# Feed-forward stage of a two-layer network: three f32 products against f32r products of high and low halves

## The diff under test

The inputs and weights of the feed-forward products are split into a high half (an f32r copy, by ScalarE) and a low half (f32 minus high, by VectorE for the inputs, GpSimd for the weights). Each f32 matmul becomes three f32r matmuls: high x high, high x low, low x high. The second input is mixed in pieces of 128x512. VectorE's subtraction for the first context chunk of layer 1 (`zl0`) moves behind the feed-forward. The norm's weight and bias rows (`lnw`, `lnb`) and one quarter of an expert's down weights (`w2_q3`) get other places, and the third and fourth quarter of the first expert's down weights are loaded after layer 1's self attention instead of with the first two. Some semaphores are merged (left out below).

```diff
-        lnw, lnb = rowx[:, 0, :], rowx[:, 1, :]
+        lnw, lnb = cK[:, :], mask8[:, :].bitcast(f32)
...
-        sb("unused_a", [P, 2 * HEADS * N], f32, mid)
+        wff_hi = sb("wff_hi", [P, 3, KT, D], f32r, mid)
...
-        w2_q3 = sb("w2_q3", [P, CT4, D], f32, mid)
...
+        ff = ExitStack()
+        sb("ff_pad", [P, B * D], f32, ff)
+        ff_hi = sb("ff_hi", [P, 3, KT, T], f32r, ff)
+        sb("ff_between", [P, 4 * KT * D], f32, ff)
+        wff_lo = sb("wff_lo", [P, 3, KT, D], f32r, ff)
+        ff_lo = sb("ff_lo", [P, 3, KT, T], f32r, ff)
+        ff.close()
...
+        w2_q3 = sb("w2_q3", [P, CT4, D], f32, ring)
...
-            sp.wait_ge(s["st_ready"], B * CT)
+            sp.wait_ge(s["k_out"], B * CT)
             sp.dma_start(lnw, row(a["L0_xattn_ln_o_w"])).then_inc(xc["wo_in"], 16)
+            sp.wait_ge(s["mbias"], B)
             sp.dma_start(lnb, row(a["L0_xattn_ln_o_b"])).then_inc(xc["wo_in"], 16)
...
-            sp.wait_ge(fs["mix"], 4 * KT)
+            sp.wait_ge(fs["mix"], 3 * KT)
...
-            def down_weights(e):
-                for q in range(KT):
+            def down_weights(e, quarters=range(KT)):
+                for q in quarters:
...
-            down_weights(0)
+            down_weights(0, (0, 1))
             sp.wait_ge(ms["y_pe"], 2 * per["y_pe"])
+            down_weights(0, (2, 3))
             up_weights(1)
...
+            for n in range(3):
+                pool.wait_ge(fs["w_hi"], n + 1)
+                if n == 1:
+                    pool.wait_ge(fs["prev"], 1)
+                pool.tensor_tensor(wff_lo[:, n], wffT[:, n], wff_hi[:, n].bitcast(f32), ALU.subtract).then_inc(fs["w_lo"], 1)
...
+                if layer == 0:
+                    act.wait_ge(fs["w_in"], 80)
+                    feed_forward_high(0)
...
                 turned(0)
+                if layer == 0:
+                    feed_forward_high(1)
+                    feed_forward_high(2)
...
+            def feed_forward_high(n):
+                act.activation(wff_hi[:, n], wffT[:, n], ACT.Copy).then_inc(fs["w_hi"], 1)
...
-            def before(n, half):
+            def pair_of(t, k, half):
+                return t[:, k, 2 * half * N:2 * (half + 1) * N].rearrange("p (b n) -> p b n", b=2)
+            def receptance(half):
                 act.wait_ge(ln["zt"], B + 2 * half + 2)
-                for k in range(KT):
-                    act.activation((xr, xk)[n][:, k, 2 * half * N:2 * (half + 1) * N].rearrange("p (b n) -> p b n", b=2), zT[:, k, 2 * half:2 * half + 2, 0:N],
-                                   ACT.Copy, scale=omu[:, n, k:k + 1]).then_inc(fs["prev"], 1)
+                for k in range(KT + 1):
+                    if k < KT:
+                        act.activation(pair_of(xr, k, half), zT[:, k, 2 * half:2 * half + 2, 0:N], ACT.Copy, scale=omu[:, 0, k:k + 1]).then_inc(fs["prev"], 1)
+                    if k:
+                        act.wait_ge(fs["mix"], half * KT + k)
+                        act.activation(pair_of(ff_hi[:, 0], k - 1, half), pair_of(xr, k - 1, half), ACT.Copy).then_inc(fs["x_hi"], 1)
             act.wait_ge(fs["om"], 1)
-            layer_norm(1, 4, after=lambda b: before(0, 0) if b == 1 else None)
-            before(0, 1)
-            before(1, 0)
-            before(1, 1)
+            layer_norm(1, 4, after=lambda b: receptance(0) if b == 1 else None)
+            receptance(1)
+            for k in range(KT):
+                act.activation(xk[:, k, :].rearrange("p (b n) -> p b n", b=B), zT[:, k, :, 0:N], ACT.Copy, scale=omu[:, 1, k:k + 1]).then_inc(fs["prev"], 1)
+            act.wait_ge(fs["mix"], 3 * KT)
+            act.activation(ff_hi[:, 1], xk, ACT.Copy).then_inc(fs["x_hi"], 1)
             for b in range(B):
                 act.wait_ge(fs["r_pe"], b + 1)
                 act.activation(rgate[:, b, :], bank(b), ACT.Sigmoid).then_inc(fs["r_out"], 1)
             for n in range(KT):
                 act.wait_ge(fs["k_pe"], n + 1)
                 act.activation(kact[:, n, :], bank(4 + n), ACT.Relu).then_inc(fs["k_relu"], 1)
+                act.wait_ge(fs["k_out"], n + 1)
+                act.activation(ff_hi[:, 2, n, :], kact[:, n, :], ACT.Copy).then_inc(fs["x_hi"], 1)
...
-            for i, (n, half) in enumerate(((0, 0), (0, 1), (1, 0), (1, 1))):
+            for half in (0, 1):
+                cols = slice(2 * half * N, 2 * (half + 1) * N)
                 for k in range(KT):
-                    to = (xr, xk)[n][:, k, 2 * half * N:2 * (half + 1) * N].rearrange("p (b n) -> p b n", b=2)
-                    dve.wait_ge(fs["prev"], i * KT + k + 1)
-                    dve.scalar_tensor_tensor(to, zT[:, k, 2 * half:2 * half + 2, 1:N + 1], mu[:, n, k:k + 1], to, ALU.mult, ALU.add).then_inc(fs["mix"], 1)
+                    to = xr[:, k, cols].rearrange("p (b n) -> p b n", b=2)
+                    dve.wait_ge(fs["prev"], half * KT + k + 1)
+                    dve.scalar_tensor_tensor(to, zT[:, k, 2 * half:2 * half + 2, 1:N + 1], mu[:, 0, k:k + 1], to, ALU.mult, ALU.add).then_inc(fs["mix"], 1)
+                dve.wait_ge(fs["x_hi"], (half + 1) * KT)
+                dve.tensor_tensor(ff_lo[:, 0, :, cols], xr[:, :, cols], ff_hi[:, 0, :, cols].bitcast(f32), ALU.subtract).then_inc(fs["x_lo"], 1)
+            for k in range(KT):
+                to = xk[:, k, :].rearrange("p (b n) -> p b n", b=B)
+                dve.wait_ge(fs["prev"], 2 * KT + k + 1)
+                dve.scalar_tensor_tensor(to, zT[:, k, :, 1:N + 1], mu[:, 1, k:k + 1], to, ALU.mult, ALU.add).then_inc(fs["mix"], 1)
+            dve.wait_ge(fs["x_hi"], 2 * KT + 1)
+            dve.tensor_tensor(ff_lo[:, 1], xk, ff_hi[:, 1].bitcast(f32), ALU.subtract).then_inc(fs["x_lo"], 1)
             for n in range(KT):
                 dve.wait_ge(fs["k_relu"], n + 1)
                 dve.tensor_tensor(kact[:, n, :], kact[:, n, :], kact[:, n, :], ALU.mult).then_inc(fs["k_out"], 1)
-            dve.wait_ge(*later("zh_ready", 1))
-            dve.tensor_tensor(zl0[:, :, :], xT0[:, :, :], zh0[:, :, :].bitcast(f32), ALU.subtract).then_inc(xc["zl_ready"], 1)
+                dve.wait_ge(fs["x_hi"], 2 * KT + 1 + n + 1)
+                dve.tensor_tensor(ff_lo[:, 2, n, :], kact[:, n, :], ff_hi[:, 2, n, :].bitcast(f32), ALU.subtract).then_inc(fs["x_lo"], 1)
             dve.wait_ge(fs["r_out"], B)
 
             def gated(b):
@@ -1417,6 +1457,8 @@
                 dve.tensor_tensor(x[:, b, :], x[:, b, :], rgate[:, b, :], ALU.add).then_inc(fs["x_ff"], 1)
             residual_norm(2, gated)
             s = xs[1]
+            dve.wait_ge(*later("zh_ready", 1))
...
             norm_turn(1, range(B), 4)
-            for b in range(B):
+            def by_tokens(n, b, k, start):
+                toks = slice(b * N, (b + 1) * N)
+                pe.matmul(bank(b), ff_hi[:, n, k, toks], wff_hi[:, n, k, :], start=start, stop=False)
+                pe.matmul(bank(b), ff_hi[:, n, k, toks], wff_lo[:, n, k, :], start=False, stop=False)
+            def low_tokens(n, b, k, stop):
+                return pe.matmul(bank(b), ff_lo[:, n, k, b * N:(b + 1) * N], wff_hi[:, n, k, :], start=False, stop=stop)
+            pe.wait_ge(fs["w_lo"], 1)
+            for half in (0, 1):
+                for b in (2 * half, 2 * half + 1):
+                    for k in range(KT):
+                        if b % 2 == 0:
+                            pe.wait_ge(fs["x_hi"], half * KT + k + 1)
+                        by_tokens(0, b, k, k == 0)
+                pe.wait_ge(fs["x_lo"], half + 1)
+                for b in (2 * half, 2 * half + 1):
+                    for k in range(KT):
+                        i = low_tokens(0, b, k, k == KT - 1)
+                    i.then_inc(fs["r_pe"], 1)
+            def hidden(n):
+                cols = slice(n * P, (n + 1) * P)
                 for k in range(KT):
-                    if b % 2 == 0:
-                        pe.wait_ge(fs["mix"], b // 2 * KT + k + 1)
-                    i = pe.matmul(bank(b), xr[:, k, b * N:(b + 1) * N], wffT[:, 0, k, :], start=(k == 0), stop=(k == KT - 1))
-                i.then_inc(fs["r_pe"], 1)
-            pe.wait_ge(fs["mix"], 4 * KT)
-            for n in range(KT):
-                product(bank(4 + n), lambda k: wffT[:, 1, k, n * P:(n + 1) * P], lambda k: xk[:, k, :]).then_inc(fs["k_pe"], 1)
+                    pe.matmul(bank(4 + n), wff_hi[:, 1, k, cols], ff_hi[:, 1, k, :], start=(k == 0), stop=False)
+                    pe.matmul(bank(4 + n), wff_lo[:, 1, k, cols], ff_hi[:, 1, k, :], start=False, stop=False)
+            def low_hidden(n):
+                cols = slice(n * P, (n + 1) * P)
+                for k in range(KT):
+                    i = pe.matmul(bank(4 + n), wff_hi[:, 1, k, cols], ff_lo[:, 1, k, :], start=False, stop=(k == KT - 1))
+                i.then_inc(fs["k_pe"], 1)
+            pe.wait_ge(fs["x_hi"], 2 * KT + 1)
+            pe.wait_ge(fs["w_lo"], 2)
+            hidden(0)
+            hidden(1)
```

(59 more changed lines are left out.)

## The program it belongs to

```python
def _L0_ffn_ref(x, W_r, W_k, W_v, mu_r, mu_k):     # on _layernorm(x)
    x_prev = concatenate([zeros((B, 1, C)), x[:, :-1, :]], axis=1)
    xr = mu_r * x + (1.0 - mu_r) * x_prev
    xk = mu_k * x + (1.0 - mu_k) * x_prev
    r = sigmoid(einsum('btc,dc->btd', xr, W_r))
    k = einsum('btc,dc->btd', xk, W_k)
    return r * einsum('btc,dc->btd', square(relu(k)), W_v)
```

## Baseline

| | us |
|---|---|
| median of 3 | 1868.24 (1867.34 to 1871.66) |
| profiled execution | 1870.49, its span 1868.8 |
| TensorE busy | 1770.7 (95%) |
| VectorE, ScalarE, GpSimd busy | 884.6, 803.2, 92.1 |
| granted clock, mean | 0.981 |
| chain that ended last, by engine | PE 73%, ACT 11%, DVE 8%, DMA 4% |

### Profiler output for the unedited kernel

One profiled execution on the slowest core, in us unless ns is written; L12 is line 12 of the kernel. 1 busy time (PEld: TensorE's weight loads), 2 busy tenths in 40 slices (PEclk: granted clock), 3 DMA queues, 4 the chain that ended last, 5 costly groups with the idle time before them and its releaser, 6 DMA issues.

```text
span 1868.8 us, 29497 instructions
## 1 busy us (share of the span) xinstructions
PE 1770.7 (95%) x12083; PEld 1207.7 (65%) x12083; DVE 884.6 (47%) x2046; ACT 803.2 (43%) x1428; POOL 92.1 (5%) x58
## 2 busy tenths in 40 slices
PE   6999999999999999899999999999999997898998
PEld 3577778687777764547767777876776644543343
DVE  6556466555656457741154136117414647522223
ACT  2134543543643444633276347328525727311111
POOL 0000000000000011000100210110020000100000
PEclk9999999999999999999999999999999999798999
DMA  4121112022012313011100100110013050359960
GB/s 154 45 90 51 35 58 96 1 91 96 1 54 83 125 46 136 1 43 48 46 1 24 45 23 2 46 46 1 24 46 113 2 204 0 125 186 384 387 234 23
DMA packets 63565, 150.31 MB, mean 80 GB/s; under 512 B 5072, under 2 KB 5072, under 8 KB 59344
## 3 DMA queue, kind: packets, MB, share of 16 engines
q1 hardware_dynamic: 63440, 148.57, 22.2%
HBM read 146.46 MB, written 2.10 MB: 79 GB/s over the span
## 4 chain that ended last, share of the span: by engine, by line
PE 73%; ACT 11%; DVE 8%; DMA 4%; DVEq 2%; issue 1%; SPq 1%; POOL 0%; ACTq 0%
PE ps L1580 7%; PE ps L2007 5%; PE ps L2152 4%; PE ps L1724 3%; PE ps L1958 3%; PE ps L2135 3%; PE ps L1960 3%; PE ps L1959 3%; PE ps L1985 3%; ACT SM L930 3%; PE ps L1696 3%; PE ps L1986 3%; PE ps L1987 3%; PE ps L1998 3%; PE ps L2022 3%; PE ps L1575 3%
## 5 line engine op out<-in xcount | busy, mean ns | idle before, releaser
L1438 DVE TENSOR_SCALAR_CACHE_REDUCE SM<-ps 128x512 f32<-128x512 f32 x256 | 164.7, 685 | 232.3 <-PE ps L1998 232.1
L2007 PEld LDWEIGHTS ps<-ident,SM 128*128 128x128 f32 x1024 | 110.4, 140 | 56.4 <-issue 31.7
L2007 PE MATMUL ps<-ident,SM 128*128 128x128 f32 x1024 | 131.7, 278 | 9.9 <-ACT SM L937 8.5
L930 ACT ACTIVATE SM<-SM,nb 128x2048 f32<-128x2048 f32 x64 | 128.4, 2012 | 0.0
L937 ACT ACTIVATE SM<-ps 128x512 f32<-128x512 f32 x176 | 94.5, 601 | 47.4 <-PE ps L2007 47.0
L1150 DVE CUSTOM_DVE_ANT_0 SM<-ps,mbias 128x512 f32<-128x512 f32 x128 | 83.5, 687 | 40.0 <-PE ps L1696 39.3
L925 ACT ACTIVATE V<-ps 128x512 f32<-128x512 f32 x64 | 38.2, 597 | 149.3 <-PE ps L1987 148.5
L1112 DVE SCALAR_TENSOR_TENSOR z<-ps,xrs,cK 128x512 f32<-128x512 f32 x64 | 48.0, 750 | 97.6 <-PE ps L1642 97.0
L723 ACT ACTIVATE SM<-ps 128x512 f32<-128x512 f32 (+1 forms) x128 | 58.1, 517 | 82.7 <-PE ps L1706 82.7
L1580 PE MATMUL ps<-Wqkv,zT 128*128 128x512 f32 x192 | 90.1, 618 | 0.9 <-ACT zT L776 0.9
L694 ACT ACTIVATE ksq<-z 128x512 f32<-128x512 f32 x64 | 40.2, 628 | 114.0 <-DVE kss L1116 82.4
(11 more groups left out here) (349 smaller groups left out, 3868.8 us busy)
## 6 DMA issues: line engine op xcount, KB each, us to landing
rowx<-in_ctx SPq DMA_DIRECT2D x16, 1024.0 KB, 7.4
w_first<-in_L_ffn_w SPq DMA_DIRECT2D x8, 2048.0 KB, 14.4
w_second<-in_L_ffn_w SPq DMA_DIRECT2D x8, 2048.0 KB, 12.5
w_second<-in_L_ffn_w SPq DMA_DIRECT2D x16, 1024.0 KB, 14.6
xTa<-ctx_t SPq DMA_DIRECT2D x8, 1024.0 KB, 5.1
xT_o<-ctx_t SPq DMA_DIRECT2D x8, 1024.0 KB, 5.1
xT<-ctx_t SPq DMA_DIRECT2D x8, 1024.0 KB, 5.2
xT_odd<-ctx_t SPq DMA_DIRECT2D x8, 1024.0 KB, 5.1
```

Source lines behind the costliest of these rows:

```text
L930: act.activation(row, row, ACT.Exp, scale=HD ** -0.5, bias=nb1[:, g % 2, h:h + 1], accum_out=rs1[:, g * X1.hpg + h:g * X1.hpg + h + 1]).th ...
L1438: dve.tensor_scalar(SM1[:, X1.half(b, g), h, c * X1.CHUNK:(c + 1) * X1.CHUNK], bank(h), 1.0, None, ALU.mult, ALU.max, accum_out=pm[:, h, c ...
L2007: m = pe.transpose(ps[:, turning(b, n), j * P:(j + 1) * P], SM1[:, X1.half(b, g), h, (4 * q + j) * P:(4 * q + j + 1) * P], ident[:, :])
```

## On the chip

The kernel needs nearly the same time, 0.20% more.

The kernel takes 1872.18 us, the median of 20 runs (1868.34 to 1878.04), for 1868.68 us before (20 runs): ratio 1.0020, 95% interval 1.0012 to 1.0028. It became slower by 3.5 us. The profiled execution took 1875.81 us, with a span of 1874.1 us.

The account below looks back on a forecast made before the run. The prediction took the start of VectorE's gate, residual and norm chain to set the feed-forward stage's end. It summed 1868.24 - 4.4 (earlier start) + 0.5 (handovers, clock) = 1864.3 us, range 1860.5 to 1868.8 us.

Parts of the forecast that it names:

- f32 products cost 0.86 us each, three f32r products 0.69 us: Feed-forward products on TensorE: 0.86 us per f32 product, 0.69 us for three f32r matmuls; 48 products save TensorE 8.3 us.
- VectorE's chain of gate, residual and norm: End of the feed-forward stage: at 3.55 us a batch, slower than the new value products (2.75), so its start counts.
- That chain starts 4.4 us earlier: VectorE's gate, residual and norm chain, starting at 825.11 before, starts 4.4 us earlier, and the query products with it.
- The hidden products start near 806.3: In the feed-forward, the hidden product waits for the second input's 1.90 us high copy, ending near 806.3, then takes 11.0 us.
- Weight splitting lies in idle stretches of ScalarE and GpSimd: Splitting the feed-forward weights falls where ScalarE and GpSimd are idle; no time of its own in the sum.
- a way to be slower: GpSimd's subtractions slow VectorE's mixing beside them: 7 us more than estimated would give 1871.5 us; slower overall had chance 0.12.
- 0.5 us for handovers and clock: Set against the gain: 0.5 us for longer handovers and a lower granted clock after TensorE's new gaps.
- The later load of 2 MB lands before its first use: The 2 MB load moved later arrives before it is first used; no time of its own in the sum.

## Afterwards

### Why the prediction was wrong

The main cause of the outcome: two GpSimd subtractions of weights (128x2048, 4.7 us each) start with the stage's first mixing piece and hold off VectorE's mixing instructions, which read two tensors in SBUF. Two pieces of 0.48 us last 4.7 us, TensorE starves and the end of the stage comes about 8 us later than without them. With these two subtractions on VectorE instead and all else of the change kept, the kernel took 0.9961 of the time of before (0.9948 to 0.9974); with only two such GpSimd subtractions added to the f32 kernel, whose results nobody uses, it took 1.0045 (1.0030 to 1.0060).

- **f32 products cost 0.86 us each, three f32r products 0.69 us**, 8.3 us less for TensorE: right as a price (48 times the rounded 0.17 us is 8.2). After the change f32r matmuls of the stage start 0.23 us apart where the granted clock is 1.00; TensorE's busy time fell by 6.5 us only, as those behind the hole came 0.43 us apart.
- **VectorE's chain of gate, residual and norm, one round for each of the four batches, sets the end, by its start and not by its length**: right. It has 3.57 us a batch (3.55 before).
- **That chain starts 4.4 us earlier**: right as a sum without GpSimd's interference. With the weight subtractions on VectorE it starts 28.39 us after the first mixing piece for 32.95 before, 4.56 us earlier; with them on GpSimd but moved ahead of the stage, 4.48 us. As the change was written it starts at 36.63, 3.68 us later.
- **The hidden products start near 806.3**, 14.1 us after the first mixing piece: they started 22.2 us after it. With the subtractions on VectorE it was 13.8. This is where the 8 us went. Most of it is the late input. ScalarE's high copy of the whole second input, which the hidden products need, ended at 811.97, 21.1 us after the first mixing piece, for 13.4 us with the subtractions on VectorE. Another 1.1 us is TensorE's own: it was still at the receptance products until 813.10, having come late to them and run part of them at 0.43 us.

```profile
810.05 1.92 ACT L926 ACTIVATE ff_hi<-qkv 128x2048 fp32r<-128x2048 f32 x1 [1.49 <-DVE qkv L1443]
```

```profile
813.10 0.39 PE L1976 MATMUL ps<-ff_hi,wff_hi 128*128 128x512 f32 x1
```

- **"Weight splitting lies in idle stretches of ScalarE and GpSimd"**: this is the step that failed. GpSimd was idle there, but VectorE was not, and an idle engine is not a free one if it holds what a busy one needs. The prediction named this as a way to be slower, at 7 us more and 1871.5 us (1864.3 + 7 is 1871.3). It measured 8.2 us from chain start to chain start (36.63 - 28.39), and 1872.18 us. The 7 us was worked out from no row, so that it came close is in part luck. The prediction left it out of the likely case, put it at nothing in the sum and gave slower only 0.12.
- **The row that could have decided it was in the trace of before.** A VectorE sum of `zT` and `cVT`, 0.69 us three times out of four, takes 6.08 us the fourth time. It starts just after a GpSimd selection and ends at 691.60, 0.55 us after the last of four GpSimd additions to `x` that follow the selection at once. That it was held is read from this coincidence, which all five traces show:

```profile
685.52 6.08 DVE L1178 TENSOR_TENSOR zT<-zT,cVT 128x512 f32<-128x512 f32 x1
```

```profile
685.44 0.72 POOL L567 TENSOR_SCALAR_AFFINE_SELECT pick<-pick 16x512 f32<-16x512 f32 x1
686.14 4.91 POOL L588 TENSOR_TENSOR x<-x,rowx 128x512 f32<-128x512 f32 x4
```

- **0.5 us for handovers and clock**: fair without GpSimd's interference. From the start of VectorE's chain to the first key product of the next block it took 31.97 us with the subtractions on VectorE and 31.24 with them earlier on GpSimd, for 31.01 before: 0.2 to 1.0 us. In the changed kernel the clock fell to 0.66 during the hole, a consequence of it. With every splitting step kept and no piece held, it was 1.00 from 790 to 806 with the subtractions on VectorE and 0.89 with them earlier on GpSimd, and the chain started 28.39 and 28.47 us after the first mixing piece. What it cost the start of the hidden products in the changed kernel is at most the 1.1 us above.
- **The later load of 2 MB lands before its first use**: the traces agree as far as they go. In the changed kernel it was issued at 1619.09, and the first expert's additions follow as before. The load wasn't tested alone, nor were the other places of the buffers. But the kernel with the subtractions on VectorE keeps them all, and from the first key product to the end of the span it took 1013.2 us for 1012.7 before. The changed kernel took 1015.1 there, and the cause of these 2 us is open.

The Trainium skill has the rule in "SBUF — State Buffer", in the section "🔬 SBUF: two separate sides": VectorE and GpSimd share a pair of ports as an exclusive lock, held for a whole instruction by whichever comes first, and VectorE needs it in a 2-port mode, or with two SBUF inputs when GpSimd reads SBUF too. The traces of the mixing pieces agree: the held ones read `zT` and `qkv`, both in SBUF, and last as long as GpSimd's instruction (4.73 and 4.7 us; 3.82 and 3.8 us with the shorter added subtractions). The sum of 6.08 us goes further than that rule: it waited through five GpSimd instructions in a row and not through one, which no run here explains.

What stays open: the variant with the subtractions on VectorE is 7.3 us faster by its ratio (4.9 to 9.7), while its stage, from the first mixing piece to the first key product, is shorter by 3.6 us. Part of the gap is that one execution is profiled: the profiled one was the slowest of this kernel's five, and is 4.8 us faster than the profiled one of before (1865.70 for 1870.49 us). Of these, 1.8 us lie ahead of the first mixing piece, 3.6 in the stage, and behind it 0.6 are lost. The stretch ahead of the stage isn't steady either. Its end, the first mixing piece, is at 792.16 in the kernel before and at 787.22 in the f32 kernel with the added subtractions, whose work up to there is the same. No run looks for a cause outside the stage.

### What to carry to other kernels

Before giving work to an idle GpSimd, look at what VectorE does at that moment: in these traces instructions with two SBUF inputs, and one with a single input, waited until the GpSimd instruction was over. The two subtractions took 4.7 us each on an idle GpSimd and held up the stage by 8 us; on VectorE, mostly while it would have waited for ScalarE, they took 2.3 us each and the stage lost next to nothing. In a trace, look for one VectorE instruction whose maximum is far over its median: the wait is booked as busy time, and no row of waits names its cause.

### What the runs showed of the hardware

- Holds can follow each other: in the changed kernel the piece held by the first GpSimd subtraction ended at 796.06, just after the second had begun (795.74), and the next piece was held until that one was over. So 9.40 us of GpSimd work cost VectorE 8.5 us (10.18 us for four pieces instead of 1.68).
- A small instruction can be held as long as a large one. A scaling of 128x32 with one SBUF input took 3.79 us instead of 0.18 beside GpSimd, until GpSimd ended (both at 731.2). A reduction (128x1024, 1.22 us) and sums with one input in PSUM (0.69 us) ran beside it at their usual length. The same page of the Trainium skill, "SBUF — State Buffer", section "Who interferes with whom", counts `tensor_scalar` among the operations that can take both ports and says that a reduction never contends on this chip; these rows agree.
